# Self-attention's queries and keys projected turned, for two tiles at a time, and stacked on their way through DRAM

**Trace summary.** One profiled execution on the slowest core, in us unless ns is written; L12 is line 12 of the kernel. 1 busy time (PEld: TensorE's weight loads), 2 busy tenths in 40 slices (PEclk: granted clock), 3 DMA queues, 4 the chain that ended last, 5 costly groups with the idle time before them and its releaser, 6 DMA issues.

```text
span 799.5 us, 18336 instructions
## 1 busy us (share of the span) xinstructions
PE 733.8 (92%) x5593; PEld 660.8 (83%) x5593; DVE 504.3 (63%) x1185; ACT 486.4 (61%) x1635; POOL 388.3 (49%) x398
## 2 busy tenths in 40 slices
PE   3998999999997599999988889999999999988898
PEld 3887888888885488889988879989999999988788
DVE  5666877877873368899995445555555555534554
ACT  2536888888885387877774455555555555544343
POOL 3203555555553265777783893897259000006430
PEclk9998999999997699999999899999999999999999
DMA  8406223223221000000042242565334111113330
GB/s 214 148 1 211 83 77 106 88 72 106 86 74 67 7 1 2 26 27 26 27 146 93 97 135 92 180 227 201 102 113 139 39 39 39 40 33 100 98 93 27
DMA packets 47628, 69.65 MB, mean 87 GB/s; under 512 B 4989, under 2 KB 39317, under 8 KB 47573
## 3 DMA queue, kind: packets, MB, share of 16 engines
q1 hardware_dynamic: 37253, 39.58, 15.3%
q0 software_dynamic: 8576, 29.10, 11.0%
q10 hardware_dynamic: 1744, 0.28, 0.2%
HBM read 40.76 MB, written 28.18 MB: 86 GB/s over the span
## 4 chain that ended last, share of the span: by engine, by line
PE 58%; DVE 13%; ACT 9%; issue 7%; POOL 3%; another core or an unknown queue 1%; DMA 1%; DVEq 0%; ACTq 0%; POOLq 0%
PE PQ L266 12%; PE PQ L268 11%; PE PQ L267 11%; PE PQ L821 4%; PE PQ L1065 3%; PE PQ L778 3%; ACT prob L1254 3%; ACT prob L1179 3%; PE PQ L806 2%; PE PQ L840 2%; DVE negm L1593 2%; DVE ptl L1355 2%; PE PQ L1000 2%; PE PQ L802 2%; PE PQ L1002 2%
## 5 line engine op out<-in xcount | busy, mean ns | idle before, releaser
L266 PE MATMUL PQ<-wts,hth 128*128 128x256 f32 x424 | 123.6, 292 | 5.9 <-issue 3.2
L268 PE MATMUL PQ<-wts,htl 128*128 128x256 f32 x424 | 119.6, 282 | 1.6 <-issue 1.5
L267 PE MATMUL PQ<-wts,hth 128*128 128x256 f32 x424 | 119.2, 281 | 0.3 <-issue 0.3
L1179 ACT ACTIVATE prob<-PQ,negm 128x128 f32<-128x128 f32 x256 | 90.3, 372 | 21.1 <-DVE negm L1465 19.4
L1355 DVE TENSOR_TENSOR htl<-PQ,hth 128x512 fp32r<-128x512 f32 x106 | 69.0, 686 | 53.1 <-ACT hth L1108 42.5
L1254 ACT ACTIVATE prob<-PQ,negm 128x77 f32<-128x77 f32 x256 | 79.5, 366 | 34.5 <-DVE negm L1593 32.7
L1108 ACT ACTIVATE hth<-PQ 128x512 fp32r<-128x512 f32 x106 | 58.6, 597 | 48.5 <-PE PQ L1065 48.4
L266 PEld LDWEIGHTS PQ<-wts,hth 128*128 128x128 f32 x424 | 80.3, 190 | 8.4 <-issue 7.9
L1325 ACT ACT_TABLE_LOAD x37 | 47.5, 1283 | 61.8 <-DVE PQ L1754 61.8
L268 PEld LDWEIGHTS PQ<-wts,htl 128*128 128x128 f32 x424 | 80.4, 190 | 1.7 <-issue 1.6
L267 PEld LDWEIGHTS PQ<-wts,hth 128*128 128x128 f32 x424 | 80.7, 190 | 0.5 <-issue 0.5
(11 more groups left out here) (237 smaller groups left out, 2253.6 us busy)
## 6 DMA issues: line engine op xcount, KB each, us to landing
slots<-zeros SPq DMA_DIRECT2D x16, 1024.0 KB, 4.3
raw<-in_L_ffn_exp_w_dram POOLq DMA_DIRECT2D x16, 1024.0 KB, 5.9
xf_sb<-slots SPq DMA_DIRECT2D x39, 128.0 KB, 2.1
slots<-y_sb SPq DMA_DIRECT2D x37, 128.0 KB, 1.7
b_all<-in_L_ffn_exp_b_dram POOLq DMA_DIRECT2D x6, 512.0 KB, 4.3
raw<-in_L_ffn_shared_w_dram SPq DMA_DIRECT2D x2, 1024.0 KB, 6.7
out_dram<-X SPq DMA_DIRECT2D x16, 128.0 KB
X<-in_x_dram SPq DMA_DIRECT2D x1, 1792.0 KB, 23.2
```

The source lines that it names most:

```text
L266: pe.matmul(o, lh, rh, start=start, stop=False)
L267: pe.matmul(o, lh, rl, start=False, stop=False)
L268: return pe.matmul(o, ll, rh, start=False, stop=stop)
L1179: last = nc.scalar.activation(prob[s][:, j, :], self_s[:, s % 2, j * P:(j + 1) * P], ACT.Exp, bias=negm[:, q, u:u + 1], accum_out=den[:, q ...
```

**Starting point.**

| what | us |
|---|---|
| median of three runs (lowest, highest) | 800.89 (798.62, 802.6) |
| the profiled execution, its span | 801.4, 799.5 |
| PE, DVE, ACT, POOL busy in the span | 733.8, 504.3, 486.4, 388.3 |
| self-attention, from its first score group to its last add into X | 60.6 to 264.6 |

**Task.**

```python
x = x + attn(layernorm(x))          # 16 heads of 16, window 64, keys padded by last_k
x = x + cross_attn(layernorm(x), ctx)   # 16 heads of 64
x = x + moe(layernorm(x))           # shared expert and 2 of 8 experts

q = (x @ Wq.T).reshape(b, l, h, dh)     # k, v likewise
k_win = k_pad[:, idx]                   # idx[l, w] = l + w, w in 0..63
scores = einsum('blhd,blwhd->blwh', q, k_win) * dh ** (-0.5)
out = einsum('blwh,blwhd->blhd', softmax(scores, axis=2), v_win)
return out.reshape(b, l, d) @ Wo.T
```

**Patch.** Queries and keys are projected turned: the weights are the stationary operand and two tiles' turned inputs (256 columns) the moving one, so the result has a query's or key's dimensions in its partitions. The 16 transposes of `stacked` a tile are gone. The high and low parts of two tiles (`flat`, 128x512 each) are written to DRAM (`queries_out`, `keys_out`), and read from there into the three stacked parts of `Q` and `K`, now of 96 rows: `queries_in`, six transfers a tile, 16 rows of 64-element runs each; `keys_in`, three transfers a tile, 32 rows of 128-element runs. All are issued by SP. The values are still projected with rows in the partitions, two tiles in a pair. The clearings of `slots` stand behind the last add into X, and POOL waits for them at the first scatter. The loops of self-attention are written out, and step i scores tile i-1, transposes with two groups of lag and projects the output of tile i-3.

```diff
@@ sync
+        def queries_out(p):
+            sp.wait_ge(a["lq"], C + p + 1)
+            for j in range(4):
+                sp.dma_start(turned_q[p].rearrange("r s (g j) b u n -> j r (s g) (b u n)", j=4)[j],
+                             flat[0][j * PR:(j + 1) * PR, :, :, :].rearrange("r s g n -> r (s g) n").bitcast(F32)).then_inc(q_out, 16)
+
+        def keys_out(p):
+            sp.wait_ge(a["lk"], C + p + 1)
+            sp.dma_start(turned_k[p].rearrange("s (g j) r n -> (j r) s g n", g=DC),
+                         flat[1][:, :, :, :].bitcast(F32)).then_inc(k_out, 16)
+
+        def queries_in(t):
+            p, u = t // 2, t % 2
+            sp.wait_ge(q_out, 64 * (p + 1))
...
+                sp.wait_ge(a["S"], C + 4 * (t - 1))
+            for c, part in enumerate((0, 0, 1)):
+                for e in range(2):
+                    rows = slice(c * PR + e * DH, c * PR + (e + 1) * DH)
+                    sp.dma_start(Q[u][rows, :, :, e, :].rearrange("r h b n -> r (h b) n").bitcast(F32),
+                                 turned_q[p, e * DH:(e + 1) * DH, part, :, :, u, :].rearrange("r h b n -> r (h b) n")).then_inc(q_in[u], 16)
+
+        def keys_in(t):
+            p, u = t // 2, t % 2
+            sp.wait_ge(k_out, 16 * (p + 1))
+            if t:
+                sp.wait_ge(a["S"], C + 4 * (t - 1) + 2)
...
+            for c, part in enumerate((0, 1, 0)):
+                sp.dma_start(K[c * PR:(c + 1) * PR, :, 2 * u:2 * u + 2, :].rearrange("p h b n -> p h (b n)").bitcast(F32),
+                             turned_k[p, part, :, :, u * P:(u + 1) * P].rearrange("h r n -> r h n")).then_inc(k_in[u], 16)
...
+        for p in range(1, NT // 2):
+            queries_out(p)
+            keys_out(p)
+            queries_in(2 * p)
+            keys_in(2 * p)
+            queries_in(2 * p + 1)
+            keys_in(2 * p + 1)
...
-        with sp.Fori(0, NT) as t:
-            sp.wait_ge(a["S"], C + t * 4)
-            clear(t * E, E)
-
-        clear(NT * E, 2)
         sp.wait_ge(a["x1"], C + NT)
         sp.dma_start(shared_b2[:, :], sb2.rearrange("(o n) -> o n", o=1).broadcast_to([P, D])).then_inc(ld["biases"], 16)
+        with sp.Fori(0, NT) as t:
+            clear(t * E, E)
+        clear(NT * E, 2)
@@ gpsimd, cross
+                if t == 0:
+                    pool.wait_ge(zeroed, 16 * (NT + 1))
...
-        pool.wait_ge(zeroed, 16 * (NT + 1))
@@ tensor
-        def stacked(m, half, done):
-            for p in range(4):
-                last = pe.transpose(self_qkv[:, half, p * P:(p + 1) * P],
-                                    m[:, 8 * half + 2 * p:8 * half + 2 * p + 2, :].rearrange("p h k -> p (h k)"), ident[:, :])
-            last.then_inc(done, 1)
...
+        def columns(o, m, begin, end):
+
+            parts = [(g, ch, left, right) for g in range(DC) for ch in range(DC) for left, right in ((0, 0), (0, 1), (1, 0))]
...
+                last = pe.matmul(o[:, g * SPAN:(g + 1) * SPAN], (WTh, WTl)[left][:, ch, at:at + P], rows,
+                                 start=ch == 0 and left == right == 0, stop=ch == 1 and left == 1)
...
+        def scores(n):
+            t, s = n // 4, n % 4
+            q, second, g = t % 2, s // 2, s % 2
+            if s == 0:
+                pe.wait_ge(q_in[q], 96 * (t // 2 + 1))
+                pe.wait_ge(k_in[q], 48 * (t // 2 + 1))
...
+                if odd and begins_pair:
+                    if s < 2:
+                        queries(p, (0, 8)[s], (8, 12)[s])
+                    else:
+                        keys(p, (0, 8)[s - 2], (8, 12)[s - 2])
+                if has_values and s == 0:
+                    values(i // 2, 0)
+                if s == 1 and is_tile(t - 2):
+                    projected_out(t - 2)
+                if has_values and s == 2:
+                    values(i // 2, 1)
@@ scalar, at the head of an even step
+            if not odd and i < NT:
+                keys_high(i // 2)
+            if is_tile(t):
+                exponentials(4 * t)
@@ vector, even step
+            if is_tile(t):
+                peaks(4 * t)
+            if is_tile(t - 1):
+                inverse_sums(4 * t - 1)
+            if not odd and i < NT:
+                keys_low(i // 2)
```

More of the change, by code:

```diff
@@ L167, in decoder_layer @@
     V0 = [reg.place(f"V0_{i}", [P, D], F32) for i in range(2)]
-    V1 = [reg.place(f"V1_{i}", [P, D], F32) for i in range(2)]
+    V1 = reg.place("V1", [P, 4, D], F32)
     negm = reg.place("negm", [P, 2, H], F32)
@@ new lines, in keys, with queries, values @@
+        def keys(p, begin, end):
+            last = columns(self_kx, 1, begin, end)
+            if end == 12:
+                last.then_inc(a["k"], 1)
+        def queries(p, begin, end):
+            if begin == 0:
+                pe.wait_ge(a["xh"], C + p + 1)
+                pe.wait_ge(a["xl"], C + p + 1)
+                pe.wait_ge(a["v"], C + p)
+            last = columns(self_qv, 0, begin, end)
+            if end == 12:
+                last.then_inc(a["q"], 1)
+        def values(p, u):
+            if u == 0:
+                pe.wait_ge(a["lq"], C + p + 1)
+            for ch in range(DC):
+                last = split_product(pe, self_qv[:, u * D:(u + 1) * D], [m[:, ch, u * P:(u + 1) * P] for m in (xth, xtl)],
+                                     (WTh[:, ch, 2 * D:3 * D], WTl[:, ch, 2 * D:3 * D]), ch == 0, ch == 1)
+            last.then_inc(a["vq"], 1)
@@ new lines, in scores @@
+        def scores(n):
+            t, s = n // 4, n % 4
+            q, second, g = t % 2, s // 2, s % 2
+            if s == 0:
+                pe.wait_ge(q_in[q], 96 * (t // 2 + 1))
+                pe.wait_ge(k_in[q], 48 * (t // 2 + 1))
+                if t % TB == 0:
+                    pe.wait_ge(a_k0, t // TB + 1)
+            if n == 0:
+                pe.wait_ge(p_act, CH_VW + 4)
+                pe.wait_ge(p_dve, CH_VW + 4)
+            pe.wait_ge(a["exp"], C + n - 1)
+            ps = self_s[:, s % 2, :]
+            turn = 1 if second or q else 0
+            pe.matmul(ps, identb[:, :], window[:, turn, :, :, :].rearrange("p j e n -> p (j e n)"), start=True, stop=False)
+            for j in range(4):
+                p = 4 * g + j
+                if second:
+                    blocks = K[:, p, 2 * q:2 * q + 2, :]
+                else:
+                    blocks = K[:, p, 1:3, :] if q else K[:, p, 0:4:3, :]
+                last = pe.matmul(ps[:, j * P:(j + 1) * P], Q[q][:, p, second, :, :].rearrange("p e n -> p (e n)"), blocks,
+                                 start=False, stop=j == 3)
+            last.then_inc(a["S"], 1)
@@ L903, in _ @@
         pe.wait_ge(p_act, CH_VW)
         pe.wait_ge(p_dve, CH_VW)
-        turned(0)
+        inputs_turned(0)
         value_products(0)
-        pe.wait_ge(a_k0, 1)
-        sweep_self_attention(pe, self_attention)
+        queries(0, 0, 12)
+        value_products(1)
+        keys(0, 0, 12)
+        value_products(2)
+        values(0, 0)
+        values(0, 1)
+        value_products(3)
+        inputs_turned(1)
+        value_products(4)
+        value_products(5)
+        sweep_self_attention(self_attention)
@@ new lines, in exponentials, with evicted @@
+        def exponentials(n):
+            t, s = n // 4, n % 4
+            act.wait_ge(a["max"], C + n + 1)
+            act.wait_ge(a["tr"], C + n - 3)
+            for j in range(4):
+                u = 4 * s + j
+                last = nc.scalar.activation(prob[s][:, j, :], self_s[:, s % 2, j * P:(j + 1) * P], ACT.Exp,
+                                            bias=negm[:, t % 2, u:u + 1], accum_out=den[:, t % 2, u:u + 1])
+            last.then_inc(a["exp"], 1)
+        def evicted(n):
+            act.wait_ge(a["tr"], C + n + 1)
+            act.wait_ge(a["pv"], C + n - 1)
+            copy(pt[1][:, :, :].rearrange("p j n -> p (j n)"), self_t[:, 1, :]).then_inc(a["ev1"], 1)
@@ L1545, in _ @@
+        normalized_self(1)
+        x_low(0)
+        dve.wait_ge(ld["x2"], 16)
+        moments(2)
+        variance(2)
         dve.wait_ge(p_pe, CH_VW)
[L1546 to L1548 removed]
+        first_keys(0)
+        dve.memset(Q[1][:, :, :, :, :].bitcast(F32), 0.0).then_inc(v_made, 1)
         values_low(0)
[L1550 removed]
+        normalized_self(2)
@@ L1553, in _ @@
+        queries_low_part(0)
+        moments(3)
+        variance(3)
+        values_low(1)
+        keys_low(0)
+        normalized_self(3)
+        values_low(2)
+        values_kept(0)
+        moments(4)
+        variance(4)
+        values_low(3)
+        x_low(1)
+        values_low(4)
+        normalized_self(4)
+        values_low(5)
+        sweep_self_attention(self_attention)
         dve.wait_ge(a["x1"], C + NT)
```

662 lines of the change are left out of this document (284 added, 378 removed).

**Forecast.** PE's own queue was taken as the bound; self-attention's first step 11.8, steps 2 to 14 141.8, last two 15.7 and tail 11.9 make 181.2 against 204.0, so 801.4 - 22.8 = 778.6, predicted 779, range 761 to 803.

**Outcome.** New time over old: 0.9737, so faster.

The changed kernel takes **778.25 us** (median of four runs, 773.74 to 783.34) against 801.53 for the kernel before beside it: a ratio of 0.9737, 95% interval 0.9694 to 0.9779. Forecast were 779 and a range of 761 to 803. The profiled execution is the longest of the four, 783.34 us, with a span 18.1 shorter than in the earlier trace rows.

What follows compares the result with a forecast made beforehand.

Steps and rivals of the forecast that it cites:

- What the change removes: PE in self-attention: 16 transposes a tile go, 1.77 us; odd steps then take 10.8, even ones 9.5 before waiting.
- What it adds: Way through DRAM: an even tile's keys land 10.8 us after the even step's start, making it 11.0 with 1.5 waiting.
- six queries_in (2.7, to 5.6): SP's queue in the even step: six query loads issued behind keys_out take 2.7 us, ending 5.6 after the start.
- Data: ... 10.0: DMA engines in the even step: after keys_out at 5.4, query packets (3.1) and key packets (1.5) end at 10.0 us.
- The clearing: Slots cleared behind the last X add: hindered nothing before, done in 46 us, first scatter 57.4 after; cost taken as nothing.
- The prologue is even: Before self-attention: 16 transposes and two evictions less balance one more tile projected, so no net change.
- No wait: Rival for even steps: packets near 9 ns or fewer other waits, 768, down to 759; chance 0.17.
- Rows and not bytes as the rate: Rival for Q and K loads: transfers filling 16 or 32 rows run slower, keys at 12.3, 789 us; chance 0.14.
- 54 ns packets: Rival for the small DMA packets: at the slow end the even step takes 14.1, total 801, no change; chance 0.06.
- Late clearings: Rival behind self-attention: clearings take 70 us and hold POOL for 12.5, giving 791; chance 0.08.
- Slower by the clock: Rival on PE: long even-step waits bring half clock, 813, or dearest issues give 828; together chance 0.15.
- What would show it: Profile signs: X adds alternating near 10.8 and 11.0, packets of 25 to 40 ns, PEclk 1.00, idle before even tiles.

Runs made afterwards that it cites:

- e2: Changed kernel with the six transfers of an even tile's queries issued ahead of keys_out instead of behind it; 804.46 us, ratio 1.0022 to the kernel before.
- e8: Changed kernel with three extra 512-byte transfers issued on SP between an even tile's queries_in and keys_in; 790.99 us, ratio 0.9867 to the kernel before.
- e6: Changed kernel with DVE's queries' low parts ahead of an eviction and three of six queries_in ahead of keys_out; 782.16 us, ratio 0.9745 to the kernel before.
- e3: Kernel before with only the clearing of slots moved behind the last add into X; 800.68 us, ratio 0.9972 to the kernel before.
- e4: Changed kernel with the clearings put back in self-attention, two behind the keys of each odd tile; 792.95 us, ratio 0.9858 to the kernel before.

**Why the prediction was right, step by step.**

**What bounds it: right.** An odd step is 9.81 us of which PE is busy 9.81.

**What the change removes: the transposes were sized too low.** Odd steps were put at 10.8 and take 9.81; even ones at 9.5 by PE, and take 9.6 without their wait (10.26 - 0.67, 11.11 - 1.51). The 0.87 and 0.90 of the earlier trace rows are only part of what a block of eight costs. In the kernel before, from a block's start to the start of what follows:

```profile
105.72 1.03 PE L778 MATMUL PQ<-ident,qs 128*128 128x128 f32 x8
106.84 0.36 PE L266 MATMUL PQ<-WTh,oth 128*128 128x256 f32 x1
...
109.17 1.06 PE L778 MATMUL PQ<-ident,ks 128*128 128x128 f32 x8
110.17 0.43 PE L840 MATMUL PQ<-pt,V 128*32 128x128 f32 x8
```

1.12 (0.09 of it idle) and 1.00, together 2.1, not 1.77. The rest of the 1.0: the transposes of the inputs, which only even steps have now (0.17), and some 0.3 of small idle times that the earlier trace rows shows (11.69 busy of 12.0) and an odd step no longer has. Even steps lose the same transposes and come out as forecast because they hold the input transposes of two tiles (0.43) and still have 0.4 of idle time (9.16 busy of 9.60). Which part of those idle times the written-out loops and the longer lag removed, and which the turned projections, no run takes apart. The projections were right: 24 matmuls take 3.2 (0.13 each) against 2.5 for 18.

**What it adds: the result was right, the way to it was not.** Even steps were to take 11.0, with 1.5 of wait, keys landing 10.8 after the start. In the step from 98.72 PE starts 11.1 after it. The parts, forecast and measured: low parts of the keys done 2.4, 2.9; keys_out issued 2.9, 3.3; queries_in issued 5.6, 7.5; keys_in issued 7.0, 8.9; from there to PE 3.8, 2.2. keys_out was to land after 2.8, and did after 3.3 (3.0 in the median). Two errors cancel.

The first is the term "six queries_in (2.7, to 5.6)". They began 0.5 late, and took 3.6, not 2.7. The 0.45 of the earlier trace rows was right for most single issues (0.45 each, 0.49 from start to start, in 107.75 too, where six took 2.85 with the keys' transfers in flight); the excess sits in one of the six, 104.53 above, which took 1.15. Before tiles 4, 8 and 12, the three longest waits of the first profile, one issue took 1.15, 1.48 and 1.29; before the other tiles none was over 0.72. A packet of the queue that the profile calls `instruction` (16 KB, some 0.95 us on one engine) was in flight with each of the three, and the issue ended 0.37 to 0.40 behind its end. Over all runs 33 of the 34 queries_in issues of over 1 us have such a packet, in e2 too, where no keys_out stood ahead of the six. It looks as if SP stood still for its next instructions; no run tests that.

The second is "Data: ... 10.0", the step that failed in the text. It put the keys' data behind the queries' and let both take 32 ns a packet. From the three stretches above, a queries' packet takes 0.466 x 2 x 16 / 830 = 18 ns, a keys' one 0.899 x 1.1 x 16 / 608 = 26, one of 1 KB 0.974 x 1.5 x 16 / 489 = 48. The queries' packets left the engines half idle as they came (46.6%), and the keys' first one passed 1.05 behind its issue, as did the first of the odd tile's queries (107.75 to 108.80). In all eleven profiles with one queue the last keys land 1.9 to 2.3 behind the end of their last issue. That issue sets the time (e8, where 0.9 to 1.0 more of issues gave 0.6 to 0.7 more of wait), and what sets it in turn is the six issues, keys_out's landing (e6) and queries_out's (e2), which stood nowhere in my sum.

**The clearing: right for where it is, and not contradicted for where it was.** In the kernel before it hindered nothing that e3 could tell from noise. The first scatter starts 58.6 after the last add, 57.8 before, released by no clearing; clearings ran at 385 GB/s. But "where it hindered nothing" did not carry over: in the changed kernel it costs 12.7 us there (e4). Its move is part of what makes the change pay.

**The sum.** First step 10.9 (forecast 11.8), steps 2 to 14 138.6 (141.8), of which even 75.4 and odd 63.2, steps 15 and 16 14.4 (15.7), tail 12.1 (11.9): 176.1 against 181.2. The odd steps would have been 58.9 at full clock; two dips give 4.4 back. "The prologue is even" was off by about 1 us: first maxima from 60.5 to 66.2 in the eleven other profiles of this kernel and its variants, 62.3 and 63.4 for the two with the old self-attention; the 69.8 of the first profile is a stray (its last_k load landed at 18.0, in the kernel before at 15.2, in the other twelve at 10.1 to 13.9, and its prologue ran at a clock of 0.76 in 20 to 40 us). The rest is 2 to 8 us longer in all twelve profiles with the new self-attention, 538.0 to 543.1 against 535.3 and 536.3. That was not foreseen, and it makes the total right: 28 less in self-attention, some 5 given back. That 779 and 778.25 lie within 1 us of each other is luck; the mechanism was right, and each part of self-attention came out within 3.2 us.

**The rivals.** No wait: wrong, all seven are there. Rows and not bytes as the rate: nothing of it shows; while the three key transfers of 32 rows passed (107.7 to 108.8), 268 GB/s went through with the engines at 0.90, and the keys reached PE 2.2 after their last issue. That the three, of different rows, ran side by side may hide such a limit, so the rule of the Trainium skill is not shown wrong, but the 5.3 us that the rival put between the last issue and the landing (7.0 to 12.3) are not there. 54 ns packets: wrong. Late clearings: wrong. Slower by the clock: its mechanism came true in part, at 4.4 us and not at 24, and e2, with waits of 2.1 to 4.1, is that rival's case: 804.46.

**What would show it.** Right: no L778; the longest idle times before even tiles' first groups; the first scatter. Wrong: adds alternating by 10.8 and 11.0 (up to tile 12 by 9.7 to 9.8 and by 10.4 to 14.5, the clock's falls included), packets of 25 to 40 ns (18 for the queries, 26 for the keys), PEclk of 1.00. Of the signs of being wrong the clock below 1 between 90 and 220 us came, and before tiles 8 and 12 issues of 0.7 us in the mean of six. The waits are mostly put down to "issue" by the profile, once to K's transfer.

**Open.** Why the rest is longer. It is not the clearings: e3 has them behind the last add and takes 536.3, e4 does not and takes 543.1. Most of it is the clock. Summed over the trace, PE's granted clock is at half for 16.5 and 17.4 us of the rest in the two profiles with the old self-attention, and for 20.5 to 31.2 in the twelve with the new; work at half clock takes twice its time, so half of that is lost. An estimate, then: 8.3 and 8.7 us lost against 10.3 to 15.6, and without that loss 527.1 and 527.5 against 526.6 to 529.9. In eight of the twelve PE also stands 1.8 to 2.0 us for a load from slots some 263 us after the last add, in the routed experts, where before it stood 0.45. Nothing of that code was changed, and no run here shows what makes the clock fall more often.

**What to carry to other kernels.**

Count what a block of instructions costs to the start of its successor, not to its own end. For transfers in one queue write down both chains, when each may start and what each waits for, before you move one: here the six issues that looked free held up the one that mattered, and cost 24 us. Look at each issue and not at the mean of six: here one long issue in every second pair made the longest waits. Where a wait can't be removed, put ready work of the waiting engine ahead of it: eight outputs and four transposes did more than any reordering of the transfers, in part by keeping the clock up.

**What the runs showed of the hardware.**

- Waits of 0.66 to 1.37 us on PE (23 of them in the ten kernels with the original order on PE) were never followed by a slower odd step. Of 33 waits from 1.48 to 2.55, 18 were, each mostly at a cost of 1.5 us, once 2.9; of seven from 2.7 up, all. The same wait at the same tile went either way from run to run (1.65 us at tile 4 in two kernels). The Trainium skill (TensorE: Matmul & The Clock Gate, HAM oscillation — how this bites in real kernels) tells of waits for DMA that bring the lower clock back in every round; these traces show it in every round only in e2_queries_ahead.
- An issue of 256 small packets on SP cost 0.45 us in most cases (six in a row 2.85), with a quarter of the packets 0.43 to 0.45, for a single packet 0.25 to 0.30. A second queue issuing beside it, or a 512 KB transfer ahead, did not change that. One issue in every second pair took 1.0 to 2.0, with a 16 KB packet of the `instruction` queue in flight. With a quarter of the packets the six behind keys_out still took 3.7 us where one of them was such (1.10).
- A transfer of keys landed 1.9 to 2.3 us behind the end of the last issue in the eleven profiles with one queue (1.94 to 2.12 in the first), and 2.3 to 3.1 with the keys on ACT's queue beside SP's.
- In 102.5:108.8 a packet of 256 B from DRAM to SBUF took 18 ns of an engine and one of 512 B 26; one of 1 KB from SBUF to DRAM took 48.
